# An attention layer and a routed expert layer: scatter-added outputs, weight splits moved, a residual stored first

### What does this kernel compute?

```python
def xattn(x, context):                       # x (32,128,256), context (32,128,192), 16 heads of 64
    q, k, v = heads(x @ Wq), heads(context @ Wk), heads(context @ Wv)
    attn = softmax(einsum('bqhd,bkhd->bhqk', q, k) / 8)
    return merge(einsum('bhqk,bkhd->bqhd', attn, v)) @ Wo + bo

def ffn(x):                                  # 8 experts, hidden size 1024, top 2
    top2_vals, top2_idx = top_k(x @ Wg + bg, 2)
    combine = onehot(top2_idx) weighted by softmax(top2_vals)
    y = gelu(x @ W1[e] + b1[e]) @ W2[e] + b2[e]          # per expert e
    return layernorm(x + sum_e combine[e] * y[e]) * gamma + beta

x = x + xattn(layernorm(x), ctx)
x = x + ffn(layernorm(x))
```

### What does the change do?

- The weights of all experts are split during attention: GpSimd takes pieces of 128x512, eight for one expert in each group, writes high and low parts, and SyncE stores them to `w_split` in HBM. The expert stage only loads ready parts, on SyncE, each load for one expert behind the use of the expert two before it; expert 0 is loaded during the last attention group.
- Each routed row carries two more columns: its routing weight and its token number (258 columns). `z` is therefore written twice by GpSimd.
- In the expert stage a slot's output is multiplied by the row's weight on eviction and added into `sum_dram`, which holds `z`, by an indirect accumulating transfer issued by GpSimd. GpSimd also issues the tile loads, and keeps weight and token columns; it waits for the accumulation of slot s-2 before it reuses the buffer of the columns.
- `x2 + beta` is stored into the output during attention. The last part loads `sum_dram`, normalises, multiplies by gamma and adds the rows to the output by accumulating transfers. `combine`, `routed_out` and the renumbering of places are gone.

```diff
+SPLIT_STEPS = {0: [0], 1: [1], 2: [2], 4: [3], 5: [4], 6: [5, 6], 7: [7]}
...
+    def load(self, eng, e):
+
+        r = e % RING
+        at = slice(r * WIDE, r * WIDE + WIDE)
+        eng.dma_start(self.b1[:, r * H:r * H + H], self.b1_src[e:e + 1, :].to_broadcast([P, H])).then_inc(self.came, 16)
+        eng.dma_start(self.b2[:, r * D:r * D + D], self.b2_src[e:e + 1, :].to_broadcast([P, D])).then_inc(self.came, 16)
+        eng.dma_start(self.w1_hi[:, at].bitcast(F32), self.w_split[4 * e + 0]).then_inc(self.came, 16)
+        eng.dma_start(self.w1_lo[:, at].bitcast(F32), self.w_split[4 * e + 1]).then_inc(self.came, 16)
+        eng.dma_start(self.w2_hi[:, at].bitcast(F32), self.w_split[4 * e + 2]).then_inc(self.came, 16)
+        eng.dma_start(self.w2_lo[:, at].bitcast(F32), self.w_split[4 * e + 3]).then_inc(self.came, 16)
...
+            def store_piece(g, n):
+                sp.wait_ge(piece_ready, g * PIECES + n + 1)
+                at = n % (PIECES // 2) * PIECE
+                for lo, src in enumerate((piece_hi, piece_lo)):
+                    row = g * 4 + 2 * (n // (PIECES // 2)) + lo
+                    to = w_split[bass.ds(row if isinstance(g, int) else sp.snap(row), 1), :, at:at + PIECE]
+                    sp.dma_start(to.rearrange("a p n -> p (a n)"), src[:, n % 2, :].bitcast(F32)).then_inc(piece_stored[n % 2], 16)
...
             def turn(g, more=True):
-                last = g - 1 if isinstance(g, int) else sp.snap(g - 1)
-                store_x2(last)
-                load_residual(g)
-                store_z(last)
+                first, last = is_first(g), is_last(g)
+                ago = g - 1 if isinstance(g, int) else sp.snap(g - 1)
+                after = g + 1 if isinstance(g, int) else sp.snap(g + 1)
+                store_piece(g, 0)
+                store_piece(g, 1)
+                if not first:
+                    sp.wait_ge(x2_ready, 2 * g)
+                    load_residual(g)
+                store_piece(g, 2)
+                if not first:
+                    store_z(ago)
                 if more:
-                    following = g + 2 if isinstance(g, int) else sp.snap(g + 2)
-                    next_x(following)
-                    next_c(following)
+                    next_x(g + 2 if isinstance(g, int) else sp.snap(g + 2))
+                store_piece(g, 3)
+                if not last:
+                    load_w1(after)
+                if not first:
+                    store_x2(ago)
+                store_piece(g, 4)
+                if more:
+                    next_c(g + 2 if isinstance(g, int) else sp.snap(g + 2))
+                if last:
+                    drained(sp, g, ("q5", 0), ("k5", 0), ("v5", 0))
+                    for half in piece_stored:
+                        sp.wait_ge(half, (NG - 1) * (PIECES // 2) * 32)
+                    weights.load(sp, 0)
+                store_piece(g, 5)
+                store_piece(g, 6)
+                store_piece(g, 7)
+                if not last:
+                    load_w2(after)
...
-                for b in range(GB):
-                    last = pool.tensor_scalar(z[:, b, :], x2[:, b, :], rstd[:, GB + b:GB + b + 1], shift[:, GB + b:GB + b + 1], ALU.mult, ALU.add)
+                for k in range(2):
+                    for b in range(GB):
+                        last = pool.tensor_scalar(z[:, b, k, 0:D], x2[:, b, :], rstd[:, GB + b:GB + b + 1], shift[:, GB + b:GB + b + 1], ALU.mult, ALU.add)
                 last.then_inc(z_ready, 1)
+                number(g)
+
+            def number(g):
+
+                pool.tensor_copy(z[:, :, :, D + 1:D + 2].rearrange("p b k n -> p (b k) n"),
+                                 ids[:, bass.ds(g, 1), :, :].rearrange("p g b k -> p (b k) g")).then_inc(numbered, 1)
+
+            def add_beta(g):
+
+                pool.wait_ge(z_ready, g + 1)
+                pool.tensor_tensor(x2[:, :, :], x2[:, :, :], beta_all[:, :].unsqueeze(1).to_broadcast([P, GB, D]),
+                                   ALU.add).then_inc(beta_added, 1)
+
+            def split(g, n):
+
+                half, at = n // (PIECES // 2), n % (PIECES // 2) * PIECE
+                src = stage[:, half, at:at + PIECE]
+                pool.wait_ge(stage_in[half], g * 16 + 16)
+                if not (is_first(g) and n < 2):
+                    pool.wait_ge(piece_stored[n % 2], g * (PIECES // 2 * 32) + 32 * (n // 2))
+                if not isinstance(g, int):
+                    carry(pool, cells[:, 5, :])
+                pool.tensor_scalar(piece_hi[:, n % 2, :], src, 1.0, 0.0, ALU.mult, ALU.add).then_inc(piece_step, 1)
+                pool.wait_ge(piece_step, g * PIECES + n + 1)
+                pool.tensor_tensor(piece_lo[:, n % 2, :], src, piece_hi[:, n % 2, :].bitcast(F32), ALU.subtract).then_inc(piece_ready, 1)
...
+            pool.wait_ge(norm_ready, NG + 2)
+            pool.wait_ge(scattered, (16 * 2 * GB) * (NG - 1))
+            for b in range(GB):
+                pool.tensor_scalar(z[:, b, 1, 0:D], x2[:, b, :], rstd[:, GB + b:GB + b + 1], shift[:, GB + b:GB + b + 1], ALU.mult, ALU.add)
+            number(NG - 1)
+            pool.wait_ge(numbered, NG)
+            add_beta(NG - 1)
...
+                sp.dma_start(tile[:, s, :], routed_in[bass.ds(row, P), :]).then_inc(first_in[s], 16)
+
+            for e in range(1, E):
+                if e >= RING:
+                    done = from_table(sp, tables.end_slot, e - RING, SLOTS + 1, 1)
+                    sp.wait_ge(y_ready, done)
+                sp.wait_ge(weights.came, LOADED * e)
+                weights.load(sp, e)
+
+            sp.wait_ge(weights.came, LOADED * E)
+            sp.dma_start(gamma_all[:, :], gamma.rearrange("(a n) -> a n", a=1).to_broadcast([P, D])).then_inc(params_in, 16)
+            sp.wait_ge(added, 16 * SLOTS)
+            for g in range(NG):
+                sp.dma_start(sum_all[:, g, :, :], rows_of(sum_dram, g)).then_inc(sum_in[g // 2], 16)
...
+            def add_rows(s, j):
+
+                pool.wait_ge(y_ready, s + 2)
+                if not isinstance(s, int):
+                    carry(pool, cells[:, 6, :])
+                pool.indirect_dma_start(
+                    out=sum_dram, out_offset=bass.IndirectOffsetOnAxis(ap=token[:, j:j + 1], axis=0),
+                    in_=y[:, j, :], in_offset=None, compute_op=ALU.add).then_inc(added, 16)
+
+            def weigh_bias(s, j):
+
+                at = from_table(pool, tables.b2_at, s, (RING - 1) * D)
+                pool.wait_ge(h_full, 2 * s + 2)
+                pool.tensor_tensor(b2w[:, j, :], b2_all[:, bass.ds(at, D)], weight[:, j:j + 1].to_broadcast([P, D]),
+                                   ALU.mult).then_inc(b2w_ready, 1)
+
+            def keep_meta(s, j):
+
+                pool.wait_ge(rt_full, s + 1)
+                if not (isinstance(s, int) and s < 2):
+                    pool.wait_ge(added, s * 16 - 16)
+                if not isinstance(s, int):
+                    carry(pool, cells[:, 7, :])
+                pool.tensor_copy(weight[:, j:j + 1], tile[:, j, D:D + 1]).then_inc(meta_ready, 1)
+                pool.tensor_copy(token[:, j:j + 1], tile[:, j, D + 1:D + 2]).then_inc(meta_ready, 1)
+
+            def load(s, j):
+
+                row = from_table(pool, tables.x_row, s + 2 if isinstance(s, int) else pool.snap(s + 2), E * REGION)
+                pool.dma_start(tile[:, j, :], routed_in[bass.ds(row, P), :]).then_inc(tile_in[j], 16)
+
+            def step(s, j):
+
+                fixed = isinstance(s, int)
+                if not (fixed and s < 2):
+                    add_rows(s - 2 if fixed else pool.snap(s - 2), j)
+                if not (fixed and s < 1) and not (fixed and s > SLOTS):
+                    weigh_bias(s - 1 if fixed else pool.snap(s - 1), 1 - j)
+                if fixed and s >= SLOTS:
+                    return
+                keep_meta(s, j)
+                pool.wait_ge(meta_ready, 2 * s + 2)
+                if not (fixed and s + 2 >= SLOTS):
+                    load(s, j)
...
+            pool.wait_ge(params_in, 16)
+
+            def add_out(g):
+                pool.dma_start(rows_of(out, g), sum_all[:, g, :, :], accum_op=ALU.add).then_inc(stored, 16)
+
+            for i in range(NG // 2):
+                pool.wait_ge(normed, 4 * i + 4)
+                pool.tensor_tensor(sum_all[:, 2 * i + 1, :, :], sum_all[:, 2 * i + 1, :, :],
+                                   gamma_all[:, :].unsqueeze(1).to_broadcast([P, GB, D]), ALU.mult).then_inc(scaled_too, 1)
+                pool.wait_ge(scaled, i + 1)
+                add_out(2 * i)
+                pool.wait_ge(scaled_too, i + 1)
+                add_out(2 * i + 1)
+            pool.wait_ge(stored, 16 * NG)
...
+            for i in range(NG // 2):
+                act.wait_ge(norm_ready, i + 1)
+                for b in range(2 * GB):
+                    one = sum_all[:, 2 * i + b // GB, b % GB, :]
```

(160 more changed lines are left out.)

315 lines of the change are left out of this document (81 added, 234 removed).

### What does the profiler show before the change?

The page is one execution under the profiler, slowest core; times in us unless marked ns, Lnnn a source line. Parts: engine busy times, 40 slices in busy tenths (PEclk is TensorE's granted clock), DMA queues, the critical chain, the costliest instruction groups (busy, mean ns, idle before and its releaser), DMA issues. The chain is left out here.

```text
span 1258.7 us, 26699 instructions
## 1 busy us (share of the span) xinstructions
PE 1049.5 (83%) x8003; PEld 917.2 (73%) x8004; DVE 710.7 (56%) x1717; ACT 578.6 (46%) x1350; POOL 486.1 (39%) x475
## 2 busy tenths in 40 slices
PE   0899999999999999999437999999999999992000
PEld 0688887888888888888426999999999999992000
DVE  4455656665565666556546555555555555553686
ACT  1566666666666666566122334334334343340121
POOL 3322435344544535353334040235502264404774
PEclk9999999999999999999658999999999999997555
DMA  6310212011111202020243131233322328102342
GB/s 171 122 35 2 68 34 85 26 59 50 38 62 37 79 25 75 0 68 18 83 154 115 43 123 38 62 104 127 98 67 61 106 75 300 38 30 67 113 143 91
DMA packets 69032, 97.28 MB, mean 77 GB/s; under 512 B 10816, under 2 KB 56896, under 8 KB 68992
## 3 DMA queue, kind: packets, MB, share of 16 engines
q1 hardware_dynamic: 52048, 46.54, 11.8%
q0 software_dynamic: 13888, 45.36, 11.1%
q10 hardware_dynamic: 3056, 4.86, 1.3%
HBM read 65.29 MB, written 31.46 MB: 77 GB/s over the span
## 5 line engine op out<-in xcount | busy, mean ns | idle before, releaser
L465 POOL TENSOR_TENSOR probs<-probs,row_rec 128x512 f32<-128x512 f32 x128 | 133.1, 1043 | 284.1 <-DVE row_rec L664 284.1
L726 DVE TENSOR_REDUCE neg_max<-s_ps 128x4 f32<-128x512 f32 x128 | 82.5, 686 | 169.9 <-PE s_ps L847 169.9
L1153 ACT ACTIVATE hid<-hid 128x512 f32<-128x512 f32 x142 | 89.8, 633 | 184.1 <-DVE hid L1194 184.1
L1244 PE MATMUL yo_ps<-w_hi,hT_hi 128*128 x568 | 165.4, 291 | 1.2 <-DVE hT_lo L1185 1.2
L542 ACT ACTIVATE probs<-s_ps,neg_max 128x128 f32<-128x128 f32 x512 | 147.6, 387 | 36.4 <-DVE neg_max L726 36.4
L1246 PE MATMUL yo_ps<-w_hi,hT_lo 128*128 x568 | 159.7, 281 | 0.0
L1245 PE MATMUL yo_ps<-w_lo,hT_hi 128*128 x568 | 159.6, 281 | 0.0
L1148 ACT ACTIVATE hT_hi<-ht_ps 128x512 fp32r<-128x512 f32 x142 | 77.4, 596 | 120.7 <-PE ht_ps L1277 120.7
L1194 DVE TENSOR_TENSOR hid<-h_ps,b_all 128x512 f32<-128x512 f32 x142 | 98.1, 692 | 58.8 <-PE h_ps L1246 31.1
L1244 PE MATMUL h_ps<-w_hi,rT_hi 128*128 x284 | 119.8, 422 | 3.1 <-DVE rT_lo L1180 2.8
L173 POOL TENSOR_TENSOR cells<-cells 128x1 f32<-128x1 f32 x44 | 8.8, 200 | 274.6 <-DVE y L1201 244.7
(11 more groups left out here) (198 smaller groups left out, 2579.3 us busy)
## 6 DMA issues: line engine op xcount, KB each, us to landing
w_stage<-in_L_ffn_W POOLq DMA_DIRECT2D x14, 1024.0 KB, 6.6
tile<-routed_in SPq DMA_DIRECT2D x71, 128.0 KB, 2.0
routed_out<-y SPq DMA_DIRECT2D x71, 128.0 KB, 1.7
xin<-in_x SPq DMA_DIRECT2D x8, 512.0 KB, 3.6
x_bo<-in_x SPq DMA_DIRECT2D x8, 512.0 KB, 5.0
x_dram<-x SPq DMA_DIRECT2D x8, 512.0 KB, 3.2
z_dram<-z SPq DMA_DIRECT2D x8, 512.0 KB, 2.9
b_all<-in_L_ffn_b POOLq DMA_DIRECT2D x8, 512.0 KB, 4.1
```

The source lines that it names most:

```text
L465: pool.tensor_tensor(probs[:, m % 2, a, :, :], probs[:, m % 2, a, :, :], row_rec[:, a, :].unsqueeze(2).to_broadcast([P, GB, P]), ALU.mult) ...
L726: nc.vector.tensor_reduce(neg_max[:, a, :], s_ps[:, a, :, :], AX_X, ALU.max, negate=True).then_inc(maxed, 1)
L1153: nc.scalar.activation(hid[:, 512 * a:512 * a + 512], hid[:, 512 * a:512 * a + 512], ACT.Gelu).then_inc(h_ready, 1)
L1244: mm(out, a_hi, b_hi, start=start, stop=False)
```

### What were the times without the change?

| what | before |
|---|---|
| time, median of 3 runs | 1260.64 us |
| the profiled execution: its own time, its span | 1260.25 us, 1258.7 us |
| busy in the span: TensorE, VectorE, ScalarE, GpSimd | 1049.5, 710.7, 578.6, 486.1 us |
| last attention matmul of the output projection (timeline) | 606.19 us + 0.28 |
| first routed tile transposed by TensorE | 646.12 us |
| output of the last slot written by VectorE | 1143.34 us + 0.42 |
| first gather of `combine` issued | 1146.65 us |
| statistics of four 128x256 tiles on VectorE in `combine`, eight aggregations, the reciprocal root chain from L208 to L218 | 1.40 us, 0.64 us, 2.83 us |
| normalising eight 128x256 tiles on ScalarE, gamma for 4 tiles on VectorE | 4.04 us, 1.22 us |
| granted TensorE clock, mean | 0.935 |

### What was predicted before the run?

TensorE was taken to bound attention and the expert stage, with no matmul in the tail; 1261 - 60 - 4 + 4 + 20 gave about 1220 us, range 1190 to 1265 (faster 0.76, same 0.05, slower 0.19).

### Faster or slower?

Run time went up by 2.5%.

The kernel became slower: 1291.62 us (median of 4 runs, 1290.24 to 1293.75) against 1260.56 us, a ratio of 1.0248 with a 95% interval of 1.023 to 1.0266. The profiled execution has a span of 1287.1 us against 1258.7.

What follows compares the result with a forecast made beforehand.

Steps and rivals of the forecast that it cites:

- the tail -60: After the last expert output: 64 gathers and their weighted sums fall away, leaving 55 us where the old tail took 115.
- the start of the experts -4: At the start of the expert stage: the split of expert 0 and the wait for the biases go, minus 4 us.
- attention +4: In attention: GpSimd's splits, second copy and beta, 18 us per group, fit its idle time but delay some probabilities, plus 4 us.
- the expert loop +20: In expert slots: GpSimd's round about 6.3 of 6.8 us; during weight loads three slots for each of seven experts lose about a microsecond.
- The way to the other side: Expert stage: accumulations land in 5 us or more, GpSimd's round takes 7.8, 71 slots lose a microsecond each, end stores drain slowly; 1285 us.

### Why was the prediction wrong?

The forecast was 1220 us and faster, from four terms: the tail -60, the start of the experts -4, attention +4, the expert loop +20. Measured: 1291.6 us against 1260.6. By the landmarks the tail gave back 52.1 us, attention and the start of the experts together cost 31.4, and the expert stage cost 49.2.

**The main cause.** GpSimd issued the tile load of slot s+2 only after the accumulation of slot s-2 had landed. That landing took 3.9 us in the median, and up to 10.7 us while the 4.6 MB of an expert were loading. GpSimd's round had nothing to spare, so TensorE stood idle for 40.3 us in six stalls and ran some microseconds at the lower granted clock behind them. With the tile load issued ahead of the accumulation, and the wait for a landing moved one slot later, the same bytes and weight loads took 1229.8 us instead of 1291.6, and no tile was waited for after the start. With the weight bytes of experts 2 to 7 left out, and GpSimd's order as it was, the kernel took 1239.0 us. With all bytes kept and spread over four slots it took 1298.5 us, with 13 shorter stalls of 35.7 us in all. So the weight bytes pull the trigger and the order in the program turns a late landing into idle TensorE.

**The expert loop, +20: the right mechanism, mis-sized, and the largest miss of a single term.** The prediction put GpSimd's round at 6.3 us, "nearly the slot"; it took 6.76 us where it ran without waiting for an output, and a slot took 6.73 us in the kernel before, so nothing was left. Of the 6.3 us, 4.8 were for issuing the accumulation (1.2) and its landing (3.6); a time to landing in the profile starts with the issue, so the issue was counted twice, and the two together took 4.0 us. What follows, the two copies and the tile load, was put at the other 1.5 us and took 2.8, 1.3 of them between the copies and the issue of the load. The step that failed is the price of the bursts: three slots of a microsecond for each expert, as if most of a late landing were absorbed. It passed through almost whole: 6.7 us of idle TensorE per stall, six times, plus the slow clock. Six intervals between outputs of 14.8 to 16.8 us, where 6.75 is the median, make it 56 us where 20 was forecast. The Trainium skill's page "DMA: Bandwidth & Descriptors", section "Issuing engines are not separate DMA queues", says that transfers issued by SyncE, ScalarE or GpSimd run on the same 16 DMA engines and interleave; the trace agrees, with GpSimd waiting 7.1 to 8.5 us for the accumulations that fell into SyncE's six loads, and about 1.7 us for others.

**A gain in the expert stage that the prediction did not see.** In the kernel before, VectorE renumbered all places in its third slot, and TensorE waited 8.5 us for the GELU behind it. VectorE's timeline of the kernel before:

```profile
666.07 2.36 DVE L1217 TENSOR_TENSOR move_step<-move 128x7 f32<-128x7 f32 x1
...
668.69 2.28 DVE L1220 TENSOR_TENSOR beyond<-place_in,regions 128x512 f32<-128x512 f32 x1
671.00 4.87 DVE L1222 TENSOR_TENSOR beyond<-beyond,move_step 128x512 f32<-128x512 f32 x1
```

The change removed this: the first interval between outputs, 16.65 us before, is 6.75 us after. So the stage grew by 49.2 us net, and the stalls cost about 58 us gross by the expert stage's time (546.4 less the 488.0 with the tile load moved).

**Attention, +4 by delayed probabilities: the wrong mechanism.** The last matmul of the output projection starts 23.1 us later than before, at 629.67 us instead of 606.54 (the 606.19 us of the table ahead of the prediction is a matmul three earlier). TensorE's waits for probabilities come to about 1 us in all. What was late is the normalised `z`: GpSimd now writes two copies, eight tiles of 0.555 us, and its one release stands behind the eighth, so TensorE's wait at the transposes of `z` grew from 8.8 to 23.8 us over seven groups, the longest from 1.4 to 3.5 us. At the three of these waits between 280 and 450 us the granted clock of the two 5 us stretches around and behind each was 0.78 to 0.88; where the wait was at most 1.4 us, before, the clock stayed at 1.00. Releasing `z` after the first copy gave back 20.2 us of the kernel's time with all splits in place. GpSimd's time for the splits and the second copy, which the prediction counted, did fit its idle time; the wait of TensorE for that copy it put at nothing.

**The start of the experts, -4: not found, about 8 us the other way.** From the last transposes of `z` to the first routed tile it took 33.0 us against 31.7, and TensorE's wait for the last `z` was 14.5 us instead of 7.6. VectorE had its statistics by 636.2 us but wrote this `z` at 642.36, behind the scatters of the group before, and GpSimd had stood 3.9 us at a piece store, while expert 0 loaded, before it could issue six of those eight scatters. With the load of expert 0 moved behind the piece stores the kernel took 1296.9 us, 5.3 more, and VectorE waited longer for the scatters (9.52 us instead of 6.14). What would bring these microseconds back is open.

**The tail, -60: right in kind, -52.** It takes 63 us, not 55. From the last output to the landing of its accumulation 5.0 us passed and to the first sums 4.7 more, near the forecast of 6 and 5. The end did not: from the issue of the last two accumulating stores, from 1272.1 us on, 15.0 us pass to the end of the span, where 8 was estimated for one store. One of these eight stores took up to 9.5 us to land, and the DMA engines are idle from about 1282; what fills the last 5 us the trace does not show. And in three of the four pairs of groups VectorE's chain of 128x8 operations lost about 2 us under GpSimd's product with gamma. One such row of VectorE's timeline after, which is 0.17 us elsewhere; GpSimd's product runs from 1243.78 to 1246.11:

```profile
1243.82 2.31 DVE L234 TENSOR_TENSOR tmp<-tmp 128x8 f32<-128x8 f32 x1
```

The Trainium skill's page "SBUF — State Buffer", section "Who interferes with whom", says that a VectorE instruction with two inputs in SBUF contends with a GpSimd instruction that reads SBUF; the trace agrees, 2.31 us beside GpSimd's 2.33. In the other two pairs the row that lost is a 128x8 operation with one tensor input, 1.94 us each.

**The way to the other side** was named with 1285 us, close to the time, but by a landing of 5 us or more and a loss of a microsecond in every slot. In the trace the median landing is 3.9 us and the median interval between outputs 6.75 us against 6.73, so the closeness of that time is luck.

With both orders mended, the tile load ahead of the accumulation and `z` released after its first copy, the kernel took 1207.7 us, 0.958 of the time before. What the change moves is worth it; the loss lay in two orders inside GpSimd's program.

### What carries over to other kernels?

When a queue's program waits for one transfer before it issues the next that another engine needs, add up its round with the landing at its slowest, beside the largest load on the DMA engines, and not at its median, and count the issue once if the time to landing contains it; if the round has nothing to spare, issue the needed load first and move the wait to the buffer's next use. When a second copy of a result is added, look where its release stands: the readers of the first copy should not wait for the second. Spreading a large load, or moving it, gave nothing back in the two runs that tried it here, as it met another transfer that something waited for.

### What did the runs show of the hardware?

- An indirect accumulation of 128 rows of 1 KB into HBM landed in a median of 3.9 us and kept GpSimd for 1.65 us by the profile; a plain scatter of such rows landed in 2.4 us in the kernel before. Beside 4.6 MB of loads it took up to 10.7 us.
- Four loads of 1 MB and the biases, issued within about 3 us, held the DMA engines at a share of 1.00 and 351 GB/s over a stretch of 10 us; spread over four slots, the parts still delayed an accumulation that they met, which landed after 9.6 us.
- In the 10 us stretch that holds most of a 6.5 us stall and the work behind it the granted clock was 0.50, the lower of the two levels (1.2 GHz).
